# Dense attention: the sixteen heads written out on TensorE, ScalarE and VectorE in place of a loop over them

## The diff under test

`turns` gave, for each of the three engines, the first nine steps of head 0 and then a hardware loop over the heads, whose body held 128 steps; the counts that the semaphores were waited for were computed from the loop's register. Now it gives the sixteen heads as numbers of the program, so that the body stands sixteen times in each engine's instructions and the counts are constants. The work, its order on each engine and the counts are the same. The loops over the heads on GpSimd and on the DMA queue stay.

```diff
-        def turns(engine):
+        def turns():
 
             yield 0, range(FIRST_STEP)
-            with engine.Fori(0, HEADS) as h:
+            for h in range(HEADS):
                 yield h, range(FIRST_STEP, FIRST_STEP + STEPS)
...
-            for h, steps in turns(nc.scalar):
+            for h, steps in turns():
...
-            for h, steps in turns(nc.vector):
+            for h, steps in turns():
...
-            for h, steps in turns(nc.tensor):
+            for h, steps in turns():
```

## The computation

```python
# dense attention, B=2, N=2048, HEADS=16, hd=16
attn = jnp.einsum('bhnd,bhmd->bhnm', q, k) * scale
attn = attn + _spatial_bias(spatial_centers, N, x.dtype)[None, None]   # non-zero for 256 x 256 scores
attn = jax.nn.softmax(attn, axis=-1)
out = jnp.einsum('bhnm,bhmd->bhnd', attn, v)
...
s = _L0_attn_ref(xn, ...)
g = _silu(_L0_ffn_ref(xn, ...))
x = x + s * g
```

## Baseline

| | before |
|---|---|
| median of 3 runs | 3315.66 us (3314.2 to 3316.36) |
| profiled execution, its own time | 3317.31 us |
| its span | 3315.5 us |
| TensorE busy | 3100.0 us (94%) |
| VectorE busy | 2413.4 us (73%) |
| ScalarE busy | 2243.5 us (68%) |
| GpSimd busy | 858.8 us (26%) |
| granted TensorE clock, mean | 0.975 |
| share of the chain of waits: TensorE, "issue" | 82%, 6% |

### Profiler output for the unedited kernel

The page is one execution under the profiler, slowest core; times in us unless marked ns, Lnnn a source line. Parts: engine busy times, 40 slices in busy tenths (PEclk is TensorE's granted clock), DMA queues, the critical chain, the costliest instruction groups (busy, mean ns, idle before and its releaser), DMA issues.

```text
span 3315.5 us, 101292 instructions
## 1 busy us (share of the span) xinstructions
PE 3100.0 (94%) x37288; PEld 1998.7 (60%) x37288; DVE 2413.4 (73%) x4643; ACT 2243.5 (68%) x4655; POOL 858.8 (26%) x952
## 2 busy tenths in 40 slices
PE   5779999999999999999969999999999999999998
PEld 3434444444444444444437777777777777777776
DVE  6778888988888888898856566666665665665664
ACT  2358888888888888888846656556556556566564
POOL 3510000000000000000024444434444444444443
PEclk9889999999999999999979999999999999999999
DMA  4541111111111111111120111110101110101110
GB/s 138 177 156 36 44 44 44 44 37 45 44 44 38 41 44 44 48 35 44 44 71 19 32 33 40 38 30 26 35 30 40 38 33 27 34 27 40 38 38 4
DMA packets 154834, 154.40 MB, mean 47 GB/s; under 512 B 15136, under 2 KB 128120, under 8 KB 154488
## 3 DMA queue, kind: packets, MB, share of 16 engines
q1 hardware_dynamic: 154488, 149.50, 13.9%
HBM read 90.73 MB, written 58.72 MB: 45 GB/s over the span
## 4 chain that ended last, share of the span: by engine, by line
PE 82%; issue 6%; ACT 5%; DVE 4%; POOL 2%; SPq 1%; DMA 0%; POOLq 0%; DVEq 0%; ACTq 0%
PE banks L1288 14%; PE banks L1328 13%; PE banks L1345 13%; PE banks L1512 8%; PE banks L1394 7%; PE banks L1524 6%; PE banks L1440 4%; PE banks L1473 4%; PE banks L1483 3%; PE banks L1405 3%; PE banks L1452 3%; DVE pair_max L1007 2%; ACT kT L837 1%; ACT qT L830 1%; ACT vw L824 1%
## 5 line engine op out<-in xcount | busy, mean ns | idle before, releaser
L1007 DVE TENSOR_REDUCE pair_max<-banks 128x1 f32<-128x1024 f32 x1039 | 1261.2, 1224 | 160.3 <-PE banks L1288 108.7
L795 ACT ACTIVATE probs<-banks 128x512 f32<-128x512 f32 x2057 | 1106.6, 601 | 195.0 <-PE banks L1328 160.1
L1288 PE MATMUL banks<-k_aug,q_aug 96*32 96x512 bf16 x8312 | 853.5, 388 | 68.2 <-issue 43.5
L1328 PE MATMUL banks<-q_aug,k_aug 98*32 98x512 bf16 x8228 | 846.3, 387 | 0.0
L1345 PE MATMUL banks<-probs,v_cur 128*32 128x256 f32 x8192 | 639.5, 384 | 0.1
L1288 PEld LDWEIGHTS banks<-k_aug,q_aug 96*32 96x32 bf16 x8312 | 242.2, 97 | 432.5 <-DVE pair_max L1007 213.8
L1512 PE MATMUL banks<-hnT,w_sb 128*114 128x128 f32 x3072 | 365.0, 276 | 0.9 <-ACT hnT L868 0.9
L1328 PEld LDWEIGHTS banks<-q_aug,k_aug 98*32 98x32 bf16 x8228 | 252.1, 97 | 188.2 <-issue 12.8
L1512 PEld LDWEIGHTS banks<-hnT,w_sb 128*114 128x114 f32 x3072 | 346.2, 179 | 22.0 <-ACT hnT L868 22.0
L1345 PEld LDWEIGHTS banks<-probs,v_cur 128*32 128x32 f32 x8192 | 263.6, 111 | 136.4 <-issue 16.1
L624 POOL TENSOR_TENSOR norms<-norms,half_power 128x8 f32<-128x8 f32 x128 | 210.5, 1644 | 442.7 <-DVE norms L1094 442.7
(11 more groups left out here) (141 smaller groups left out, 4071.7 us busy)
## 6 DMA issues: line engine op xcount, KB each, us to landing
acc_scratch<-acc_sb SPq DMA_DIRECT2D x128, 256.0 KB, 2.4
heads_win<-acc_scratch SPq DMA_DIRECT2D x512, 64.0 KB
q_aug<-q_parts SPq DMA_DIRECT2D x34, 192.0 KB, 2.8
k_aug<-k_parts SPq DMA_DIRECT2D x34, 192.0 KB, 2.8
q_parts<-parts SPq DMA_DIRECT2D x48, 128.0 KB
k_parts<-parts SPq DMA_DIRECT2D x48, 128.0 KB
x_in<-in_x SPq DMA_DIRECT2D x10, 512.0 KB, 4.1
q_aug<-q_parts SPq DMA_DIRECT2D x34, 128.0 KB, 2.4
```

The source lines that it names most:

```text
L795: nc.scalar.activation(probs[:, step % PRING, :], banks[:, (use - first_use) % SRING, :], ACT.Exp, scale=SCALE).then_inc(prob_ready, 1)
L1007: nc.vector.tensor_reduce(pair_max[:, q, half:half + 1], banks[:, 4 + 2 * (t % 2):6 + 2 * (t % 2), :], AX.XY, ALU.max).then_inc(smax_read, 1)
L1288: last = nc.tensor.matmul(banks[m:m + CT, 4 + t % 4, :], q_aug[0:TERM_ROWS, b, q * P + m:q * P + m + CT], k_aug[0:TERM_ROWS, b, kq * BANK: ...
L1328: last = nc.tensor.matmul(banks[m:m + CT, (use - use_of(first_step)) % SRING, :], k_aug[0:AUG, b, kb * P + m:kb * P + m + CT], q_aug[0:AUG ...
```

## Forecast, written ahead of the run

TensorE was taken to set the pace of the dense attention; 15 turns x 3.0 us = 45 us saved from 3316 gives 3271, with perhaps a few us more from constants. Predicted 3273 us, 3250 to 3294.

## On the chip

The edit saved 1.7% of the run time.

The changed kernel takes 3258.86 us (median of 4 runs, 3258.13 to 3259.42), the kernel before 3316.01 us beside it. The ratio is 0.9827, 95% interval 0.981 to 0.9844: 57 us (1.7%) faster, clear of the noise. The profiled execution has a span of 3257.3 us.

What follows compares the result with a forecast made beforehand.

Steps and rivals of the forecast that it cites:

- Each turn of the loop costs 4.8 us, and 3.0 of it go: Dense attention, TensorE's loop: a turn costs 1.8 us in place of 4.8, so 15 x 3.0 = 45 us are saved.
- With the clock still falling: Case at the 15 turns: TensorE's clock still drops after the shorter stop; 15 x 1.7 = 26 us saved, 3290 us.
- Some 1.8 us of the gap stays, as a wait for GpSimd that the jump hides: Start of a head: TensorE's first weighted-value matmuls wait for GpSimd's copy and three multiplications; 1.7 us goes, 1.8 stays.
- The shorter idle time mostly does not bring the clock down: After each head's start: TensorE's clock mostly stays up, so a turn costs 1.8 us and the time is 3271.
- Waits on constants may give a few us more: Semaphore waits on constants in place of register counts: possibly a few us more saved.
- The other side: Written-out stream starves TensorE as the jump does, say twice a head: 3316 + 15 x 4.8 = 3388 us; slower 0.04.

## Afterwards

### Why the prediction was right, and which term was too small

The forecast was 3273 us, between 3250 and 3294; the kernel takes 3259 us where it took 3316.

**The cause.** TensorE sets the pace of the dense attention, and at each of the 15 jumps back to the top of its loop it stood for 2.9 us (43.5 us in all) and then ran for a while at 1.2 GHz in place of 2.4. With the jumps gone it stands 1.6 us for GpSimd (24.0 us in all), and falls to the low clock at 2 places in place of 15. That is 19.5 us of idle time, and some 23 us of clock: there is 61.4 - 6.8 = 54.6 us less time at the low level, sixteen times 3.4 us, and a fall of 3.4 us costs 1.4 to 1.5 us (an estimate from heads with and without a fall, below). A third part, some 14 us, comes from VectorE's register instructions. Together that is some 56 us, where 57 are measured and 55.0 of them between the first and the last transposes of the dense attention. That the jump makes the stop is shown: with two heads in each turn of the loop, counts in registers everywhere, there were 7 stops of 2.9 us, and at the 8 places where head follows head without a jump only 1.5 us of waiting for GpSimd.

**"Each turn of the loop costs 4.8 us, and 3.0 of it go."** This is the sum of the forecast, 15 x 3.0 = 45 us. The 15 groups of 16 steps in which one head follows on another took 241.1 us before and take 196.6 now, 44.5 us less. With the clock still falling the sum took 1.7 us in place of 3.0, which puts a fall at 1.3 us; 1.4 is measured.

**"Some 1.8 us of the gap stays, as a wait for GpSimd that the jump hides."** Right: 1.6 us, 15 times. This was read off the timeline before: GpSimd's third multiplication ended at 570.76 us, TensorE's matmuls that need it started at 572.56. Two runs show it. GpSimd's multiplications put ahead of its wait for the last head gave 27 us on the changed kernel (3231.6 us) and nothing on the kernel before (ratio 1.0001, interval 0.9991 to 1.0011).

**"The shorter idle time mostly does not bring the clock down."** It came out so here, 2 falls in 15, and in part by luck. With TensorE alone written out the idle time was the same 1.6 us, and the clock fell at 8 of the 15 seams (the places where head follows head); with eight falls the changed kernel would have taken some 8 us more (an estimate, 6 x 1.4). With ScalarE and VectorE alone written out TensorE idled 2.8 us at each and it fell at 11 of 15; in the kernel before, at 2.9 us, at all 15; in the kernel with two heads in a turn, at none of the 8 seams with a stop of 1.5 us. With GpSimd's order turned round there was no stop and no fall. So the length of the stop alone does not decide a single seam, and what does is open.

The Trainium skill, page "TensorE: Matmul & The Clock Gate", section Terms, prices time at the lower clock at that time multiplied by what the ratio lacks of one, here a half. Heads with and without a fall of 3.4 us in one run gave 91.31 - 89.95 = 1.4 us with TensorE alone written out, and 90.47 - 89.01 = 1.5 us in the changed kernel, or 0.4 of it, a little less.

**"Waits on constants may give a few us more."** This is the term that was mis-sized: it was left out of the sum, and is worth 11 us where it shows by itself and some 14 us in all. An ordinary group of 16 steps fell from 10.98 to 10.87 us, 1228.7 to 1217.6 us over all 112. That hides a part, as before the change a group behind a fall of the clock was shortened by it (10.75 in place of 10.98 us). Like with like, heads without a fall took 89.95 us with TensorE alone written out and take 89.0 now, 0.95 us less in each of 16. The engine is VectorE, which in these groups has 0.25 us of idle time in 11. Its timeline with TensorE alone written out (VectorE still on registers), and then after the change:

```profile
514.04 7.76 DVE L1013 TENSOR_REDUCE pair_max<-banks 128x1 f32<-128x1024 f32 x6 [0.24 <-PE banks L1294]
521.92 0.17 DVE L1022 TENSOR_TENSOR row_max<-pair_max 128x4 f32<-128x4 f32 x1
```
```profile
513.86 3.85 DVE L1007 TENSOR_REDUCE pair_max<-banks 128x1 f32<-128x1024 f32 x3
517.74 0.16 DVE L1016 TENSOR_TENSOR row_max<-pair_max 128x4 f32<-128x4 f32 x1
```

From the end of the last reduction (521.80 and 517.71 us) to the small operation that needs it 0.12 us pass with registers and 0.03 with constants. In the instruction record the wait sits on a register instruction in the first, and on the operation itself in the second. From start to start it is 1.348 against 1.259 us, and 18 ns more are lost at the next reduction, 0.107 us a group, 0.86 us for the eight of a head and 14 us for the sixteen heads. The run with TensorE and VectorE written out and ScalarE left in its loop took 3259.3 us, the full gain, while TensorE alone took 3284.0. Of these 25 us, six falls of the clock fewer are some 8, and the 0.95 us of each head are 15.

**The other side.** The fear was that the written-out instructions starve TensorE. They don't: no stop of TensorE for its own instructions stands in the list of its waits over 1400 us, and the instruction queue that follows TensorE moved less (211 blocks in place of 252).

**What stays open.** What decides whether the clock falls at a single seam is not shown, and so 8 us or so of the gain rest on how the falls came out. Of the 0.95 us by which a head without a fall grew with VectorE left on registers, the 0.107 us of each of its eight groups make 0.86; the last 0.1 us is not placed.

### What to carry to other kernels

On the engine that sets the pace, look at the idle time with reason "issue" (time in which the engine waited for nothing but its own instructions) at each turn of its loop and at the granted clock behind it; if the turns are few and the body long, write them out, there and on any engine that is nearly full, and leave the loops of the others. Look at the length of the body before you put more into a turn: a jump that was cheap can become dear (VectorE's, below). Then ask of every stop that is to go which other engine's chain ends inside it: here 1.6 of 2.9 us came back as a wait for GpSimd, and the order of three small operations gave half as much again as the whole change (27 us to 57). A cover of this kind is also why an edit that looks good may measure nothing until the stop above it is gone.

### What the runs showed of the hardware

- A jump back costs TensorE 2.9 us on average, and about two more 16 KB blocks of instructions: 15 jumps with a body of 128 steps moved 252 blocks, 7 jumps 236. In the DMA record of the kernel before one such block starts at 568.9 us, just behind TensorE's last issue at 568.6, and takes 1.6 us; TensorE's next instruction is seen at 572.1. TensorE's branch is itself recorded as 3.5 to 4.3 us long, over the whole stop; VectorE's is recorded with 56 ns and its next instruction follows 0.3 us after it. The Trainium skill, page "Advanced Engine Details and Errata", section Control Flow Timing, has 108 ns for a compare-and-branch. The records here differ in both directions: 45 to 56 ns on ScalarE and VectorE, and microseconds on TensorE. Its section ISA Cache gives lines of 16 KB, 256 instructions; the size of the queue's packets agrees (4.13 MB in 252).
- What a jump costs moved with the length of the loop's body. From the branch to the loop's next register instruction, VectorE took 0.3 us with 186 instructions in the body; with two heads in a turn, 370 instructions, it took 2.9 to 3.5 us at each of the seven jumps. ScalarE with 426 took 2.5 to 3.1 us, TensorE with some 3,300 took 3.6 to 4.3, and GpSimd with 19 took 0.16. That a body longer than some limit has to be fetched again fits this and the blocks above; the limit itself was not looked for.
- ScalarE pays for its jump too (branch at 568.99 us, next register instruction at 571.81), but it had its work done and waited for TensorE anyway: taking the jump away was worth nothing (3259.3 us with it, 3258.9 without).
- With the count in a register, VectorE's wait for its own last reduction sits on a register instruction of its own, and the next operation starts 0.09 us later than with a constant (1.348 against 1.259 us from start to start).
- The same idle time brought TensorE's clock down at some seams and not at others of one run (8 of 15 at 1.6 us, with TensorE alone written out).
